# Edge windows of 9 nodes instead of 5, a rebuilt opening, and the head means subtracted on VectorE

## The diff under test

Windows hold 9 nodes and 375 edges in three slices of 125, so a group takes 14 rounds of 6 matmuls with 225 columns in place of 25 rounds of 4 matmuls with 125 columns. The begin of each window is found in two steps: three values of dst per partition and a product with a column of ones give a segment of 275 edges, which is gathered and counted. The sample broadcast and the copies of the edge lists in DRAM go. Counts of group 0 begin when the first third of the tables is there. The low halves of three weights, the subtraction of the head means and the product with the inverse deviation move from GpSimd to VectorE; the sums for kv are taken with a column of ones beside the products. Six rounds of counts stand between the aggregation matmuls (one every three blocks), eight between the gates. The raw weights' buffer is no longer kept over both phases.

```diff
-WIN = 5
-WINDOWS = NODES // WIN
-RUN = 256
-HALVES = RUN // P
-WPI = TPG
-ROUNDS = GROUP // (WIN * WPI)
-RING = 5
-EARLY = 2
-LATE = [[10, 11, 12], [13, 14, 15, 16], [17, 18, 19, 20], [21, 22, 23, 24]]
-SETS = WINDOWS // TILE
-STRIDE = 33
-SAMPLES = EDGES // STRIDE
+WIN = 9
+PARTS = 3
+PART = 125
+RUN = PARTS * PART
+WPG = -(-GROUP // WIN)
+WPT = -(-TILE // WIN)
+WINDOWS = FULL_GROUPS * WPG + WPT
+SETS = -(-WINDOWS // P)
+WPI = 2
+SLICES = WPI * PARTS
+ROUNDS = WPG // WPI
+PADDED = WPG * WIN
+RING = 4
+EARLY = 6
+LATE = [[[6], [7], []], [[8], [9], []], [[10], [11], []], [[12], [13], []]]
+COARSE = 275
 COLS = EDGES // TILE
+FEW = COLS // COARSE
 KEYS = WIN * SRC_BLOCKS
+FIVE = 5
+ZROW = 2 * (P + 1)
...
-            sp.dma_start(dst_raw[:, :], dst_v).then_inc(ld_dst, 16)
-            for to, of in zip(ends_d, (dst, src)):
-                sp.dma_start(to[0:EDGES].rearrange("(p c) -> p c", p=TILE),
-                             of.rearrange("(p c) -> p c", p=TILE)).then_inc(st_ends, 16)
+            sp.dma_start(few[:, :], dst.rearrange("(p c) -> p c", p=TILE)[
+                :, 0:COLS:COARSE], allow_slow_non_contiguous=True).then_inc(ld_few, 16)
...
-                if c == 0:
-                    sp.wait_ge(samp_ready, 1)
-                    sp.dma_start(samp_d.rearrange("(p c) -> p c", p=TILE), samp[:, :]).then_inc(
-                        st_samp, 16)
-                    sp.wait_ge(st_samp, 16)
-                    sp.dma_start(samp_b[0:TILE, :], samp_d.unsqueeze(0).broadcast_to(
-                        [TILE, SAMPLES])).then_inc(ld_sampb, 16)
...
+            pool.wait_ge(begin_ready, 1)
+            for k in range(SETS):
+                pool.indirect_dma_start(
+                    out=seg[:, k, :], out_offset=None,
+                    in_=dst.rearrange("(a b) -> a b", b=COARSE),
+                    in_offset=bass.IndirectOffsetOnAxis(ap=begin[:, k:k + 1], axis=1)
+                ).then_inc(ld_seg[k], 16)
+
+            def gather(k):
+                pool.wait_ge(start_ready, k + 1)
+                for to, of in ((e_dst, dst), (e_src, src)):
+                    pool.indirect_dma_start(
+                        out=to[:, k, :], out_offset=None,
+                        in_=of.rearrange("(a b) -> a b", b=RUN),
+                        in_offset=bass.IndirectOffsetOnAxis(ap=start[:, k:k + 1], axis=1)
+                    ).then_inc(ld_edges[k], 16)
+
+            def inverse(c):
+
+                pool.wait_ge(mv_ready, c + 1)
+                g_.tensor_tensor(rstd[:, 0, 5 * c:5 * c + 5], rstd[:, 1, 5 * c:5 * c + 5],
+                                 half_pow[:, 0, 0:5], ALU.pow).then_inc(pow_ready, 1)
+
+            for c in range(SETS):
+                inverse(c)
...
-            pool.wait_ge(head_sum, 1)
-            pool.wait_ge(st_xn, 96)
-            for c in range(5):
-                v = xs_chunk(c).rearrange("p b (h c) -> p (b h) c", c=HEADC)
-                g_.tensor_tensor(v, v, by_head(c, 0), ALU.subtract).then_inc(head_dev, 1)
-
-            pool.wait_ge(ld_whi, 48)
-            for j, (hi, lo) in enumerate((w_rel, w_root, w_fc)):
-                pool.wait_ge(ld_raw[j % 2], 16 * (j // 2 + 1))
-                g_.tensor_tensor(lo[:, :, :].rearrange("p k n -> p (k n)"), raw[:, j % 2, :],
-                                 hi[:, :, :].rearrange("p k n -> p (k n)"),
-                                 ALU.subtract).then_inc(wlo_ready, 1)
-            pool.wait_ge(head_inv, 1)
-            pool.wait_ge(head_dev, 5)
-
-            for c in range(5):
-                v = xs_chunk(c).rearrange("p b (h c) -> p (b h) c", c=HEADC)
-                g_.tensor_tensor(v, v, by_head(c, 2), ALU.mult).then_inc(z_ready, 1)
-            for c in range(1, 5):
-
-                pool.wait_ge(z_ready, c + 1)
-                if c > 1:
-                    pool.wait_ge(zsum_ready, c - 1)
-                g_.tensor_tensor(zsum, zsum if c > 1 else xs_chunk(0), xs_chunk(c),
-                                 ALU.add).then_inc(zsum_ready, 1)
...
+            norm(0)
+            norm(1)
+            tables(0)
+            b, turn = pro("cols")
+            act.wait_ge(pro_ready[b], turn)
+            a_.activation(colsT[:, :], gen[b][:, 0:P], ACT.Copy).then_inc(pro_free[b], 1)
+            norm(2)
+            take_count(0, 0, 0)
+            take_count(0, 0, 1)
+            norm(3)
+            for it in range(2, 5):
+                take_count(0, 0, it)
+            norm(4)
+            for it in range(5, ROUNDS):
+                take_count(0, 0, it)
+                if it in (6, 8):
+                    tables(it // 2 - 2)
...
-            def build(g, it, r, tiles):
-
+            def build(g, parity, it):
+
+                r = ring_at(parity, it)
                 n = ROUNDS * g + it
                 pe.wait_ge(oh_ready, n + 1)
-
-
-                pe.wait_ge(cnt_taken, n + (2 if r == 0 else 1))
-                T = tiles * HALVES
-                a = oh_a[:, r, 0:P * T].rearrange("p (a t) -> p a t", t=T)
-                k = oh_k[:, r, 0:KEYS * T].rearrange("p (k t) -> p k t", t=T)
-                for u in range(tiles):
-                    for h in range(HALVES):
-                        ins = t_.matmul(ps_cnt[r % 2][:, u * KEYS:(u + 1) * KEYS],
-                                        a[:, :, u * HALVES + h], k[:, :, u * HALVES + h],
-                                        start=(h == 0), stop=(h == HALVES - 1))
+                pe.wait_ge(cnt_taken, n + 1)
+                a = oh_a[:, r, :].rearrange("p (a t) -> p a t", t=SLICES)
+                k = oh_k[:, r, :].rearrange("p (k t) -> p k t", t=SLICES)
+                for u in range(WPI):
+                    for h in range(PARTS):
+                        ins = t_.matmul(ps_cnt[it % 2][:, u * KEYS:(u + 1) * KEYS],
+                                        a[:, :, u * PARTS + h], k[:, :, u * PARTS + h],
+                                        start=(h == 0), stop=(h == PARTS - 1))
                 ins.then_inc(cnt_ready, 1)
...
+            send_tables(0)
+            for it in range(ROUNDS):
+                build(0, 0, it)
+                if it in (5, 7):
+                    send_tables((it - 3) // 2)
...
+                early = rounds(s.build_tiles, range(EARLY))
+                for it in range(SRC_BLOCKS):
+                    if it % 3 == 2 and it // 3 < len(early):
+                        build(s.g + 1, 1 - s.parity, it // 3)
...
+                    aggregate(s, it)
...
-                            for it in LATE[j][q:q + 1 + q // 2]:
-                                build(s.g + 1, it, it % RING, s.build_tiles)
+                        for it in rounds(s.build_tiles, LATE[j][q]):
+                            build(s.g + 1, 1 - s.parity, it)
...
+            dve.wait_ge(ld_few, 16)
+            me.did(v_.tensor_copy(few_f[:, :], few[:, :]))
+            me.settle()
+            dve.wait_ge(row_ready, 1)
+            for c in range(FEW):
+                v_.tensor_scalar(over[:, c, :], thr_row[:, :], few_f[:, c:c + 1], None,
+                                 ALU.is_gt).then_inc(over_ready, 1)
+            b, turn = pro("few")
+            dve.wait_ge(pro_ready[b], turn)
+            me.did(v_.tensor_scalar(past[:, :], gen[b][:, 0:SETS], 1.0, float(COARSE), ALU.max,
+                                    ALU.mult))
+            me.settle()
+            v_.tensor_scalar(begin[:, :], past[:, :], -float(COARSE), None, ALU.add).then_inc(
+                begin_ready, 1)
...
-                ins = v_.tensor_scalar(junk[:, 0:SAMPLES] if k % 2 else
-                                       junk[:, SAMPLES + 1:2 * SAMPLES + 1], samp_b[0:TILE, :],
-                                       thr[:, k:k + 1], 0.0, ALU.is_lt, ALU.add,
-                                       accum_out=cnt[:, k:k + 1])
...
+            def find(k):
+
+                dve.wait_ge(ld_seg[k], 16)
+                me.did(v_.tensor_scalar(junk, seg[:, k, :], thr[:, k:k + 1], 0.0, ALU.is_lt,
+                                        ALU.add, accum_out=fine[:, k:k + 1]))
+                me.settle()
+                me.did(v_.scalar_tensor_tensor(past[:, k:k + 1], fine[:, k:k + 1],
+                                               -float(COARSE), past[:, k:k + 1], ALU.add,
+                                               ALU.add))
+                me.settle()
+                v_.tensor_scalar(start[:, k:k + 1], past[:, k:k + 1], float(EDGES - RUN), None,
+                                 ALU.min).then_inc(start_ready, 1)
...
+            def one_hot(g, parity, it):
+
+                dve.wait_ge(cnt_ready, ROUNDS * g + (it + 1))
+                r = ring_at(parity, it)
+                at = bass.ds(SLICES * ROUNDS * g + it * SLICES, SLICES)
+                for to, tab, w in ((oh_a, a_tab, P), (oh_k, k_tab, KEYS)):
+                    ins = v_.tensor_tensor(
+                        to[:, r, :].rearrange("p (a t) -> p a t", t=SLICES),
+                        iota_rep[0:PART, 0:w, :],
```

(224 more changed lines are left out.)

494 lines of the change are left out of this document (202 added, 292 removed).

## The program it belongs to

```
xn = layernorm(x)                                  # 3125 x 256
agg = segment_sum(xn[src], dst, 3125)              # 103125 edges, sorted by dst
h = relu(agg @ W_rel + b_rel + xn @ W_root)        # 512 wide
i, g, o = gates(h @ W_ih.T + b_ih + b_hh)
gnn = (sigmoid(o) * tanh(sigmoid(i) * tanh(g))) @ W_fc + b_fc
k, v = per-head norm of xn (8 heads of 32), with weights and biases
kv = sum over nodes of k^T v / 3125                # per head, 32 x 32
x = x + gnn + xn @ kv + xn
x = x + top-2 of 8 experts(layernorm(x))           # 256 -> 1024 -> 256
```

## Baseline

| what | value |
|---|---|
| median time | 1333.22 us |
| profiled execution: own time, span | 1334.04 us, 1331.6 us |
| busy over the span | TensorE 1064.9, VectorE 719.2, ScalarE 553.3, GpSimd 349.1 us |
| mean granted TensorE clock | 0.937 of full speed |
| TensorE busy, 110 to 170 us | 24.8 of 60 us, granted clock 0.59 and 0.67 |
| TensorE busy, 170 to 200 us | 17.8 of 30 us |
| TensorE busy, 200 to 230 us | 29.5 of 30 us |
| TensorE busy, 300 to 800 us | 464.3 of 500 us |
| VectorE busy, 0 to 200 us | 136.1 of 200 us |
| graph stages, then experts | to about 930 us, then to the end |

### Its profile

How to read it: one execution, slowest core, us unless ns; L and a number is a source line. 1 busy time by engine, 2 the same in 40 slices (tenths; PEclk the granted TensorE clock), 3 DMA queues, 4 the chain that set the end, 5 groups by cost and what they waited for, 6 DMA issues and landing times. The chain is left out here.

```text
span 1331.6 us, 28651 instructions
## 1 busy us (share of the span) xinstructions
PE 1064.9 (80%) x8805; PEld 1005.5 (76%) x8806; DVE 719.2 (54%) x2052; ACT 553.3 (42%) x1413; POOL 349.1 (26%) x364
## 2 busy tenths in 40 slices
PE   0002469999989989998997999997199999999993
PEld 0002459899879979987996999887199999999993
DVE  0978854556456545645654565433255455455552
ACT  0504124443434424343442434421256566566562
POOL 2382400003101010210101021021144666456521
PEclk9997689999989989998998999996589999999997
DMA  7420020001001010100101010010565555645634
GB/s 214 158 69 16 0 94 3 25 1 40 13 30 31 10 42 1 40 14 29 32 10 42 1 40 12 21 25 20 183 166 156 128 130 134 164 91 144 145 48 120
DMA packets 67290, 87.93 MB, mean 66 GB/s; under 512 B 8992, under 2 KB 58450, under 8 KB 66839
## 3 DMA queue, kind: packets, MB, share of 16 engines
q1 hardware_dynamic: 41074, 54.88, 13.8%
q0 software_dynamic: 26112, 31.71, 11.1%
HBM read 63.87 MB, written 26.67 MB: 68 GB/s over the span
## 5 line engine op out<-in xcount | busy, mean ns | idle before, releaser
L835 PE MATMUL bank<-oh_k,oh_a 128*128 128x125 f16 x1250 | 190.6, 290 | 63.2 <-DVE oh_k L1191 44.1
L196 PE MATMUL bank<-hTh,w_ihh 128*128 128x250 f32 (+1 forms) x624 | 190.4, 305 | 4.8 <-DVE hTl L1427 4.7
L647 POOL DMA_INDIRECT rows_d<-rows,posu x50 | 65.3, 1306 | 486.4 <-DVE posu L1405 429.2
L713 ACT ACTIVATE counts<-bank 128x250 f16<-128x250 f32 (+3 forms) x325 | 121.9, 376 | 167.4 <-PE bank L835 164.6
L835 PEld LDWEIGHTS bank<-oh_k,oh_a 128*128 128x128 f16 x1250 | 115.9, 119 | 91.0 <-DVE oh_k L1191 41.6
L1191 DVE TENSOR_TENSOR oh_a<-iota_rep,a_tab 128x512 f16<-128x512 f16 (+1 forms) x325 | 142.5, 439 | 75.4 <-PE bank L835 57.8
L197 PE MATMUL bank<-hTl,w_ihh 128*128 128x250 f32 (+1 forms) x624 | 175.8, 282 | 0.0
L198 PE MATMUL bank<-hTh,w_ihl 128*128 128x250 f32 (+1 forms) x624 | 175.5, 281 | 0.0
L844 PE MATMUL bank<-counts,xn 128*128 128x250 f16 (+2 forms) x1300 | 172.8, 279 | 3.0 <-issue 2.8
L1901 DVE TENSOR_TENSOR gTl<-bank,gTh 128x256 fp32r<-128x256 f32 x224 | 94.8, 424 | 148.5 <-ACT gTh L1763 141.9
L844 PEld LDWEIGHTS bank<-counts,xn 128*128 128x128 f16 (+1 forms) x1300 | 130.9, 104 | 20.9 <-issue 4.1
(11 more groups left out here) (232 smaller groups left out, 2303.7 us busy)
## 6 DMA issues: line engine op xcount, KB each, us to landing
raw_e<-in_L_ffn_W SPq DMA_DIRECT2D x32, 512.0 KB, 7.0
x_blk<-rows_d SPq DMA_DIRECT2D x29, 260.0 KB
w1h<-in_L_ffn_W POOLq DMA_DIRECT2D x7, 1024.0 KB, 10.0
w2h<-in_L_ffn_W POOLq DMA_DIRECT2D x7, 1024.0 KB, 13.0
out<-acc_d SPq DMA_DIRECT2D x1, 3125.0 KB, 12.3
raw<-in_L_gnn_W_ih SPq DMA_DIRECT2D x6, 512.0 KB, 3.4
xn_row<-xn_d SPq DMA_DIRECT2D x12, 250.0 KB
x_row<-in_x SPq DMA_DIRECT2D x12, 250.0 KB
```

Source lines behind the costliest of these rows:

```text
L196: nc.tensor.matmul(out, lh, rh, start=start, stop=False)
L647: pool.indirect_dma_start(out=rows_d, out_offset=bass.IndirectOffsetOnAxis(ap=posu[:, u, c:c + 1], axis=0), in_=rows[:, u, :], in_offset=N ...
L713: a_.activation(to, of, ACT.Copy).then_inc(cnt_taken, 1)
L835: ins = t_.matmul(ps_cnt[r % 2][:, u * KEYS:(u + 1) * KEYS], a[:, :, u * HALVES + h], k[:, :, u * HALVES + h], start=(h == 0), stop=(h == ...
```

## Forecast, written ahead of the run

Preparation, with VectorE busy 136 of 200 us, bounds the opening, then TensorE, 92 to 95% busy, bounds the stages. 1333 - 70 (opening) - 48 (stages) = 1215 us, range 1178 to 1265; experts untouched.

## Measured

New time over old: 1.0642, so slower.

The changed kernel took 1418.55 us (median of two, 1418.01 to 1419.08) against 1333.22 us: 1.0642 times as long, 95% interval 1.0616 to 1.0668. It is slower by 85 us where 118 us less were forecast. The profiled execution's span is 1416.4 us.

A forecast was written before the change was run, and what follows sets the result against it.

The forecast's parts named there:

- the counts' matmuls: In each stage on TensorE: 84 matmuls of 225 columns replace 100 of 125 at the same step, 9.5 against 11.4 us.
- The rival: Strided operands cost by the column (step 0.19 us), one-hots slow, opening gives only 30 us: near 1399 us; slower 0.02.
- The opening: Before stage 0: sample broadcast, DRAM copies and five searches go; stage 0 begins near 130 instead of 200 us.
- VectorE's work in the stages: One-hots of 768 and 1350 elements: 14 x 1.40 = 19.6 us a stage, against 25 x 0.83 = 20.8.
- The waits: In the stages, TensorE's waits for one-hots and ScalarE's copies, 2.4 us a stage; evenly spread early rounds save about 2.
- the forecast's two gains: Opening 70 us less; stages 4 us less each over 12 stages, 48 us.

## Looking back

### Why the prediction was wrong

- **The step that failed: the counts' matmuls.** The prediction read that matmuls of 128 and of 256 columns both start 0.11 to 0.12 us apart, gave the counts' matmuls the same distance from start to start (the step) before and after, and so had 84 of 225 columns save 1.9 us a stage against 100 of 125. Measured, they start 0.30 us apart: 84 x 0.30 = 25.2 us a stage against 100 x 0.113 = 11.3, 14 us more, of which 12.2 show in the stage (56.9 to 69.1 us). This is the main cause of the outcome: 146.6 us over twelve stages. The matmuls that served as the measure read consecutive addresses; the counts' matmuls take the columns that stream through TensorE, their moving operand, from every sixth fp16 element, 12 bytes apart. With 225 columns read from consecutive addresses the step was 0.10 us and the kernel took 1234.5 us, 184 us less; with the weights made consecutive instead it took 1420.6 us, no less. With the two windows' one-hots laid apart, so that columns are 6 bytes apart and the counts stay as they are, the step was 0.16 us and the kernel took 1281.0 us.
- **Why it looked safe.** The old 0.11 us was an accident of two prices: 125 columns x 0.87 ns (the price at 8 bytes) is 0.109 us, the same as the step of the 128-column fp32 matmuls. Reading the old kernel's columns from consecutive addresses brought its step to 0.07 us. Equal steps of matmuls of different shape and type do not show a common floor.
- **The rival was named and sized too small.** That strided operands cost by the column stood in the prediction as the strongest way to not faster, at 0.19 us a step and 5 us a stage, and the chance of a slower kernel was put at 0.02. The direction was right. The size was 14 us a stage, some 165 us over twelve, which alone outweighs the 118 us of all forecast gains. The profile of the kernel before already held a check: 125 columns at one a clock of 2.4 GHz are 0.05 us (estimate), and the counts' matmuls were 0.11 apart.
- **The rule of lines beside the runs.** The Trainium skill, "Advanced Engine Details and Errata", section "SBUF Cachelines", has 16-byte lines and wants at least two hits on a line for full speed. The direction agrees with the runs: columns 12 bytes apart leave fewer than two hits a line and cost 1.39 ns against 0.42. The border does not: at 8 bytes, two hits a line, a column already cost 0.87 ns, and at 6 bytes 0.68. The Trainium skill, "SBUF — State Buffer", section "Door 1: The DMA port swizzle", gives 8 bf16 elements as a free stride. The runs with fp16, of the same two bytes, measured a price from 3 elements on. The measurement decides.
- **The opening was right in its sum.** Stage 0 was expected 70 us earlier, from a sum of VectorE's old durations (about 103 us) and some 22 us of waiting for the first edges; it began 72.4 us earlier, at 122.4 us. VectorE was busy for 99.7 of these 122.4 us and idle for 22.7. That the waits agree so well is partly luck: only about 6 us of them were for the search of the first edges, and 8.4 were for TensorE's products later on. The one-hots ran there at the late rate (856 ns for 1350 elements against 767 for 500 before), and GpSimd had no work from 50 us on; whether its operations were what slowed the old ones, and how much is owed to moving the subtraction of the head means (7.1 us on VectorE, 11.5 on GpSimd before), was not tried apart.
- **VectorE's work in the stages was right** (1.40 us a round of one-hots expected, 0.553 + 0.857 = 1.41 measured).
- **The waits were not.** About 2 us a stage were to be saved by spreading the early rounds. TensorE's waits for one-hots over the twelve stages stayed at 20.1 and 20.2 us; only those for ScalarE's copies went, 7.8 us in all, 0.65 a stage. In the kernel with the columns at consecutive addresses the stage nevertheless gained the 4.0 us of the forecast (56.9 to 52.9). There the step fell to 0.10 us and gave 11.3 - 8.4 = 2.9 us, more than the 1.9 in the sum, and the waits gave about 1.3, with one of 7.5 us for a transfer that the kernel before had once, less than the 2 in the sum: two errors of opposite sign, so the agreement is luck.
- **Not in the sum: the last stage.** It took 11.8 us more, running at a granted clock of 0.50 (1.2 GHz) from about 963 us on, where the old one had 1.00 for some 20 us. In the four other kernels with windows of 9 nodes it cost the same (88.0 to 88.9 us against 76.8), each time behind a wait of 2.6 us. That the wait brings the fall about was not tried and stays open; the kernel before fell to 0.50 with TensorE busy and no wait for 19 us ahead of it.

With the columns at consecutive addresses the forecast's two gains are both there: the opening is 73.5 us shorter (70 forecast) and the twelve stages 47.5 (48 forecast). The last stage is 11.5 us longer and the experts 10.3 (one block more, from other routing), and the span is 99.2 us shorter (1232.4 against 1331.6).

### What to carry to other kernels

Price a matmul from a row of the same type and operand layout, never from the start-to-start time of a matmul of another kind; if columns at one per clock don't account for its step, find out what does before changing the size. Slices interleaved for VectorE's sake are paid for by TensorE at every column: going from four to six interleaved fp16 slices raised the price of a column from 0.87 to 1.39 ns, and laying the two windows one behind the other brought 1418.6 to 1281.0 us at the cost of 0.23 us per VectorE operation. A TensorE that is 95% busy may still be waiting for its operand; compare the time from start to start with what the columns need.

### What the runs showed of the hardware

- The fp16 moving operand of a matmul was read equally fast with columns 2 and 4 bytes apart (0.42 and 0.43 ns a column, 221 to 225 columns, estimates from the durations of one); at 6, 8, 10 and 12 bytes a column cost 0.68, 0.87, 1.07 and 1.39 ns, nearly in proportion to the bytes, with no jump between 8 and 10 bytes.
- How far apart the weights' columns lie mattered little: loads of 128 columns took 128 ns at 12 bytes and 113 ns consecutive, and the kernel took 1418.6 and 1420.6 us.
- One VectorE comparison over 1350 fp16 elements took 857 ns when groups of six lay together and 1088 ns with groups of three and one more dimension.
- A wait of 2.6 us at a granted clock of 1.00 was followed by 0.50 for the rest of the stage although TensorE was busy throughout from 963 to 1004 us, with matmuls of 126 columns. The kernel before held 1.00 from 888 to about 907 us over the same matmuls and then fell to 0.50 without a wait.
